# Four chained attention layers: a new order for the key and query projections and the maxima of the last layer

## The edit

Only the list of layer 3 is changed, and what follows from it. `q(3)` is projected with the other queries before the groups, into the fourth slot of `qs`, so that it waits for the last unit of layer 2 and no longer for unit 0 of layer 3. Between two key projections there is always a query or value projection. `fill` is spread by a new function: the maxima of unit 2 over groups 3 to 13, those of unit 3 over groups 15 to 22; groups 0 to 2 and 14 have none. `k(3)` stands in group 7 and `k(3, 1)` in group 11.

```diff
+def spread(steps, first, last):
+    count = last - first + 1
+    cuts = [len(steps) * i // count for i in range(count + 1)]
+    return {first + i: steps[cuts[i]:cuts[i + 1]] for i in range(count)}
...
-        steps += in_parts([q(0), k(0, 1), q(1), k(1), k(1, 1), v(4), v(5), v(6), v(7), q(2), k(2), k(2, 1)], early(done), 17)
+        steps += in_parts([q(0), k(0, 1), q(1), v(4), k(1), v(5), k(1, 1), q(2), v(6), k(2), q(3), v(7), k(2, 1)], early(done), 18)
...
+    plan = None
     if n == 3:
-        after = len(fill) * (L.kt + 1) // span
-        fill[after:after] = [q(3), k(3), k(3, 1)]
+        two = fill.index(("maxT", 3, 2)) + 1
+        plan = {}
+        for part, first, last in ((fill[:two], 3, 13), (fill[two:], 15, 22)):
+            plan.update(spread(part, first, last))
+        plan[L.kt - 1] = plan[L.kt - 1] + [k(3)]
+        plan[L.kt + 3] = plan[L.kt + 3] + [k(3, 1)]
...
+        if plan is not None:
+            part = plan.get(g, [])
...
-            return qs[:, u if n != 3 else u % UB]
+            return qs[:, u]
...
-                eng.wait_ge(pv_done, last_pv(unit_at(2, 3) if u < UB else unit_at(3, u - UB)))
+                eng.wait_ge(pv_done, last_pv(unit_at(2, 3) if u < UB or kind == "q" else unit_at(3, u - UB)))
```

More of the change, by code:

```diff
@@ L378, in k_of, with wait_unit_buffers @@
             return ks1[:, u // 4, u % 4] if n == 1 else k_slot(n, u, half)[:, head]
-        def wait_unit_buffers(eng, g):
+        def wait_unit_buffers(eng, g, kind):
             n, u = UNITS[g]
@@ L547, in _ @@
                             hd = L.hd
-                            wait_unit_buffers(sp, g)
+                            wait_unit_buffers(sp, g, kind)
                             if kind == "k" and n == 2 and u == 0:
```

## What the kernel has to compute

```python
h = jnp.concatenate([x, latents], axis=1)          # x: the context, 512 tokens
q = (latents @ q_w + q_b).reshape(b, k_len, NH, DH)
kv = (h @ kv_w + kv_b).reshape(b, p + k_len, NH, DH, 2)
attn = jnp.einsum('bkhd,bnhd->bhkn', q, kmat) / DH
attn = jax.nn.softmax(jnp.where(mask, attn, -jnp.inf), axis=-1)
attn_out = jnp.einsum('bhkn,bnhd->bkhd', attn, v)
```

## Baseline

| | |
|---|---|
| median of 3 runs | 4301.14 us (4297.38 to 4302.05) |
| the profiled execution | 4311.11 us, of which 4309.5 us are the span of its instructions |
| PE busy | 3736.4 us, 87% |
| DVE, ACT, POOL busy | 35%, 27%, 7% |
| mean granted clock of PE | 0.943 of 2.4 GHz |

### One profiled run, no edit

One profiled execution on the slowest core, in us unless ns is written; L12 is line 12 of the kernel. 1 busy time (PEld: TensorE's weight loads), 2 busy tenths in 40 slices (PEclk: granted clock), 3 DMA queues, 4 the chain that ended last, 5 costly groups with the idle time before them and its releaser, 6 DMA issues. The chain is left out here.

```text
span 4309.5 us, 39566 instructions
## 1 busy us (share of the span) xinstructions
PE 3736.4 (87%) x14128; PEld 1798.2 (42%) x14128; DVE 1525.2 (35%) x2792; ACT 1183.0 (27%) x1404; POOL 293.4 (7%) x228
## 2 busy tenths in 40 slices
PE   5998988889799898878979989887897989988799
PEld 2444533334344553333434455333343445533334
DVE  2415443530340544343034054434303305443430
ACT  1312323241131232324113133222412313322340
POOL 3000011000100001100010000110001000011000
PEclk9999999999899999989989999998998999999899
DMA  6322153311622215331162221533116221153401
GB/s 125 66 88 40 21 103 48 59 32 50 126 68 82 36 23 101 47 64 28 51 126 65 84 34 26 99 55 59 25 54 128 66 82 31 25 99 55 68 16 59
DMA packets 151761, 271.10 MB, mean 63 GB/s; under 512 B 15520, under 2 KB 22372, under 8 KB 151544
## 3 DMA queue, kind: packets, MB, share of 16 engines
q1 hardware_dynamic: 151556, 268.35, 30.8%
HBM read 152.95 MB, written 4.19 MB: 36 GB/s over the span
## 5 line engine op out<-in xcount | busy, mean ns | idle before, releaser
L908 ACT ACTIVATE pt<-score_banks 128x1024 f32<-128x1024 f32 x768 | 761.0, 1022 | 950.3 <-PE score_banks L769 482.4
L639 PE MATMUL bank<-xT,w 128*128 128x512 f32 x1664 | 755.4, 601 | 38.3 <-ACT xT L881 23.4
L1038 DVE TENSOR_REDUCE mcol<-bank 128x1 f32<-128x512 f32 x528 | 359.3, 689 | 469.7 <-PE bank L737 466.2
L639 PEld LDWEIGHTS bank<-xT,w 128*128 128x128 f32 x1664 | 315.9, 192 | 396.5 <-issue 370.4
L765 PE MATMUL score_banks<-qs,ks 99*128 99x512 f32 (+1 forms) x1280 | 450.7, 429 | 23.6 <-DMA qs<-nm_lo 12.6
L737 PE MATMUL bank<-ks,qs 97*128 97x512 f32 (+1 forms) x784 | 344.8, 453 | 137.7 <-DMA ks<-k_full 49.5
L1021 DVE TENSOR_REDUCE mcol<-score_banks 128x2 f32<-128x1024 f32 x248 | 301.7, 1223 | 426.2 <-PE score_banks L728 411.6
L838 PE MATMUL score_banks<-w,wide 128*128 128x512 f32 x1024 | 443.4, 592 | 0.0
L1035 DVE CUSTOM_DVE_ANT_0 bank<-bank,wide 128x512 f32<-128x512 f32 x416 | 284.7, 708 | 260.5 <-PE bank L737 259.9
L737 PEld LDWEIGHTS bank<-ks,qs 97*128 97x128 f32 (+1 forms) x784 | 155.0, 198 | 396.2 <-issue 349.1
L728 PE MATMUL score_banks<-ks,qs 97*128 97x512 f32 x496 | 275.4, 639 | 46.5 <-issue 23.8
(11 more groups left out here) (110 smaller groups left out, 3003.3 us busy)
## 6 DMA issues: line engine op xcount, KB each, us to landing
ks<-k_high SPq DMA_DIRECT2D x136, 256.0 KB, 5.7
w<-in_up SPq DMA_DIRECT2D x32, 1024.0 KB, 5.0
w<-in_down SPq DMA_DIRECT2D x32, 1024.0 KB, 5.3
qs<-q_high SPq DMA_DIRECT2D x112, 256.0 KB, 6.7
ks<-k_full SPq DMA_DIRECT2D x72, 256.0 KB, 7.8
w<-in_v SPq DMA_DIRECT2D x16, 1024.0 KB, 5.4
w<-in_q SPq DMA_DIRECT2D x16, 1024.0 KB, 8.1
qs<-q_full SPq DMA_DIRECT2D x64, 256.0 KB, 6.0
```

The lines of the kernel that those rows point to most:

```text
L639: last = nc.tensor.matmul(o[:, :], wt[:, c, cols[0]:cols[1]], src[:, c, :], start=(c == 0), stop=(c == NC - 1))
L908: nc.scalar.activation(pt[:, i % PTB], score_banks[:, 2 * (i % 2):2 * (i % 2) + 2, :], ACT.Exp, scale=L.scale).then_inc(exp_done, 1)
L1038: ins = nc.vector.tensor_reduce(col, bank[:, :], AX.X, ALU.max)
```

## Forecast, written ahead of the run

PE's idle time and half clock in layer 3's attention were taken as all the change can win. A 28.6, B 52.5 and C 130.1 make 211.2 us against 236.0, 99 saved over four batches: 4202 us, range 4178 to 4228.

## On the chip

Faster: a run takes 2.4% less time than it did.

The changed kernel takes 4202.15 us (median of 4 runs, 4186.91 to 4204.76) against 4301.6 us (4297.38 to 4307.85): a ratio of 0.976, 95% interval 0.9734 to 0.9787. The forecast was 4202.

The account below looks back on a forecast made before the run.

Parts of the forecast that it names:

- A: Layer 3 attention, projections until the first early maxima: unchanged by the change, 28.6 us a batch.
- B: Early maxima of units 0 and 1 woven with projections: 52.5 us a batch, 1.9 more than before.
- start of the groups: Third and fourth scores wait for exponentials behind ACT's clearing of k(2, 1): 2.0 us a batch.
- first score of unit 2: Group 15: its rows queue behind k(3, 1)'s DMAs and the output weights' load; 0.8 us, between 0 and 2.
- work in C: PE's work in the 32 groups: 121.7 us less q(3), so 118.1 a batch.
- C: The 32 groups of layer 3's attention: 118.1 work, 10.5 waits and 1.5 clock, 130.1 us a batch.
- clock in C: Loss to half clock in the 32 groups: 1.5 us a batch, between 0 and 4.2.
- The clock in B: Half-clock loss after the wait ahead of the early maxima: 3.2 us a batch, taken to stay.
- the last of the forecast's signs of being wrong: In the groups: a window at 0.50 clock with hardly an idle time ahead of it.
- The waits did come back: Rival: each tight key or row landing is late to its upper bound, 6.0 us more a batch, 4226; chance 0.13.
- the rival on the clock at the start of the groups: Clock stays low there: 2.7 us more in C and as much in B, 4224; chance 0.08.
- VectorE did not become the bound: Rival: VectorE becomes the bound in the eight groups with four maxima, 4310 us and above; chance 0.02.

Follow-up runs that it names:

- e1: The changed kernel with both key projections of unit 3 back to back at the end of group 7: 4225.83 us.
- e2: The kernel before with only the new early list (q(3) early, no key after a key), maxima and unit 3's keys as before: 4242.94 us.
- e3: The kernel before with only the new plan of the groups, early list as before, q(3) in group 9: 4231.5 us.
- e4: The changed kernel with the maxima of unit 2 spread over groups 0 to 13 in place of 3 to 13: 4237.7 us.
- e7: The changed kernel again, unaltered, on the same chip as the faster order: 4201.43 us.
- e5: The kernel before, list untouched, with two buffers each for k_full and k_high, used in turn: 4243.2 us.
- e9: The changed kernel with unit 2's maxima in groups 3 to 12, unit 3's in 14 to 21, k(3, 1) in group 10: 4190.47 us.
- e6: The changed kernel with v(7) behind the last early keys, maxima in groups 2 to 12 and 14 to 21, k(3, 1) in group 10: 4183.81 us.
- e8: The changed kernel with only the last early keys one place earlier, a value projection behind them: 4186.55 us.

## Looking back

### Why the prediction was right

**The mechanism and the sum.** Per batch, forecast and measured (first batch; range over the four in brackets where it differs):

| term | forecast | measured |
|---|---|---|
| A | 28.6 | 28.60 |
| B | 52.5 | 48.30 (to 49.63) |
| start of the groups | 2.0 | 1.6 |
| first maximum of unit 2 | 0.3 | 0 |
| end of unit 0 | 0.95 | 0.94 |
| end of unit 1 | 1.45 | 0.95 |
| seven more groups of four maxima | 1.2 | 1.24 |
| keys' ring bank, both | 0.6 | 0.35 |
| turns of units 2 and 3 | 2.1 | 2.0 |
| first score of unit 2 | 0.8 | 1.69 (from 1.08) |
| first score of unit 3 | 1.1 | 1.28 |
| work in C | 118.1 | 121.57 |
| clock in C | 1.5 | 0 (to 3.3) |
| C in all | 130.1 | 131.83 (to 134.43) |
| attention | 211.2 | 208.73 (to 211.37) |

Each wait stood where it was put, and e1 to e4 show that the two long ones come back when either cause does. That the time came out at 4202 to the microsecond is luck: on the mean of the four batches B is 3.6 us shorter than forecast and C 2.9 longer, and these errors cancel. Two terms were mis-sized, and one held:

- *The clock in B*: 3.2 was carried over from before; the granted clock of B is 1.00 in all four batches. The wait ahead of the early maxima is 2.5 us in place of the 3.37 of the earlier trace rows, and after it the clock stays up here; in e7, the same kernel, it does not in every batch (last section).
- *The clock in C*: 1.5 held on the mean, and for the reason that was given, the waits that the start keeps. The first batch loses nothing; busy times of 123.21, 123.17 and 124.85 in place of 121.57 make 1.6, 1.6 and 3.3 us in the others. In the second batch the clock is full through the first four scores, the third of which waits 1.42 us, and 0.50 right behind them:

```profile
1835.76 0.73 PE L779 MATMUL score_banks<-qs,ks 99*128 99x512 f32 x2 [1.42 <-ACT pt L922]
...
1837.35 1.94 PE L820 MATMUL bank<-pt,v 128*32 128x512 f32 x8
```

```profile
1832.84:1837.20 4.36, 2.76 (x10) 1.32 (x8) 0.00 (x0) 3.73 (x5) 1.26 (x1) 1.00 0.98 357
1837.35:1840.60 3.25, 3.25 (x17) 0.59 (x16) 0.00 (x0) 1.12 (x2) 0.00 (x0) 0.50 1.05 161
```

So group 0 lasts 7.98 us there and 6.35 in the first batch, with the same waits. The fourth batch has a second such stretch, at 3984.23 us, behind a wait of 0.95: something near the last of the forecast's signs of being wrong, a window at 0.50 in the groups with hardly an idle time ahead of it. The page of the Trainium skill that was weighed ("TensorE: Matmul & The Clock Gate", section on what is actually happening), by which alone, the forecast said, the short waits would cost no clock, was further from this trace than the 1.5.
- *The work in C*: 118.1 forecast, 121.57 busy at full clock. A short wait costs more than the bracket ahead of it, because the ends of overlapped products are modelled late. The group with four maxima in the timeline above lasts 4.34 us, from 869.01 to 873.35. The forecast had 2.98 + 4 x 0.234 + 0.17 = 4.09: 0.25 more for each of eight such groups, 2.0 in all. Read from start to start in the same way, the other 1.5 lie in groups with other short waits: 0, 8, 15, 16 and 22 (group 8, from 821.81 to 826.68 us, has 0.94 of waiting and 3.93 of work where 3.68 was forecast). My account of before closed at 156.6 against 156.74 although its work was too small in the same way: its two groups with four maxima from 837.09 and 889.72 last 4.33 too. Half of the busy time at half clock had been taken as lost, an upper bound; that this made the account close all the same is my reading, not a test.

**The whole span.** The profiled executions differ by 124 us, the medians by 99.5. The four attentions account for 4 x 236.3 - 4 x 210.5 = 103 (96 by the profiled execution of e7). Layers 0 to 2, which the change leaves as they were, take 2726 us in the profiled execution of before and 2707 in that of the changed kernel, in windows that begin and end with the same products; the remaining 2 lie behind the attention. These 19 us are inside what the versions differ by there (last section), so they are not put down to the change, and the median is the measure. Why the other three executions of the changed kernel took 14 to 18 us more than the profiled one no trace shows. The profiled one of e7, the same kernel, took 9 us more, and its attentions 7, with half clock in B of two batches.

**The rivals.** The waits did come back in part (first score of unit 2 above its 0.8, the first maxima of unit 1 wait 0.9 and 1.1 us in two batches), to some 1 us and not 6. Of the rival on the clock at the start of the groups only what the sum already held came, 1.5 on the mean and not 2.7 more. VectorE did not become the bound: its 49.95 us in C are 38% of it.

### What to carry to other kernels

When an engine that works in order must wait for a DMA before it may refill a buffer, look at what stands behind that instruction: here 10 to 12 us of waiting on ScalarE held the keys' eviction and the exponentials, and through them PE. Putting other work between two uses of the buffer, and the consumers of what it loads a full transfer later, are two separate repairs: with only the buffer's wait removed (e5), 16.6 of the 21.0 us of PE's two long waits stood ahead of the consumers. Cost a short wait from one start to the next, not by the idle time printed ahead of an instruction, and look at the granted clock behind it.

### What was not expected of the hardware

- A wait of 1.4 us can cost as much again in clock. The third score waits 1.42 to 1.44 us in the changed kernel, e1, e7 and e9; in 12 of their 16 batches the granted clock is 0.50 right behind it, and group 0 takes 7.6 to 8.1 us in place of 6.35. In e6 and e8, where the wait is 0.65, group 0 takes 5.6 us in all eight batches and the clock stays at 1.00. Group 0 of the second batch, in the changed kernel and in e8:

```profile
1832.84:1840.82 7.98, 6.38 (x26) 1.92 (x25) 0.00 (x0) 5.00 (x6) 1.26 (x1) 0.79 0.99 264
...
1829.36:1834.94 5.58, 4.75 (x27) 1.74 (x25) 0.69 (x1) 3.79 (x4) 0.00 (x0) 1.00 1.09 197
```

- The same wait was not always followed by the same clock. With the 2.5 us ahead of the early maxima, 6 of the 32 batches of the eight versions that have it saw half clock right behind it, a seventh only later in B, and the changed kernel's first four none; with the 3.4 us of before, e3 and e5, all 12 did. In e7, the changed kernel again, two batches have half clock in B, at 51.60 and 51.35 us against 49.91 and 49.28 in the others.
- The layers that no version touched (0 to 2, e5 left out) took between 2704 and 2726 us over four batches from one profiled execution to the next, with equal work. Differences of a few us between medians here can come from there, so versions near each other are better compared by the windows of the stage that was changed.
